# Moving a split and two elementwise instructions between steps of GpSimd's program in a selective-scan loop

## What was changed

Per unit, the four split instructions are issued after the products of steps 2, 3, 4 and 5 (before: 3, 5, 11 and 13), the `dt` instruction after that of step 6 (before: 7), and the `du` instruction after that of step 7 (before: 9). Nothing else is altered; the instructions and their number stay.

```diff
 SOFTPLUS_STEP = 6
-SPLIT_STEPS = (3, 5, 11, 13)
+SPLIT_STEPS = (2, 3, 4, 5)
@@ block.gpsimd, in the loop over units u and steps k, after the product of the step
                     if u + 1 < UNITS and k in SPLIT_STEPS:
                         pool_split(pool, u + 1, SPLIT_STEPS.index(k))
+                    if u + 1 < UNITS and k == 6:
+                        pool_dt(pool, u + 1)
                     if u + 1 < UNITS and k == 7:
-                        pool_dt(pool, u + 1)
-                    if u + 1 < UNITS and k == 9:
                         pool_du(pool, u + 1)
```

## The program it belongs to

```python
xc = _silu(conv_b + causal_conv4(xi))
dbl = xc @ x_proj_w.T                                  # 8 columns for dt, 16 for B, 16 for C
dt = softplus(dbl[..., :8] @ dt_proj_w.T + dt_proj_b)
Bm, Cm = dbl[..., 8:24], dbl[..., 24:]
dA = exp(dt[..., None] * A);  dBu = (dt * xc)[..., None] * Bm[:, :, None, :]
# over the 256 tokens, for each of 16 states:
h = dA_t * h + dBu_t;  y_t = sum over states of h * C_t
y = (y + xc * D) * silu(z);  out = y @ out_proj_w.T
```

## The kernel as it stood

| what | value |
| --- | --- |
| time, median of 3 runs (lowest to highest) | 1365.97 us (1363.49 to 1366.84) |
| profiled execution, its own time | 1368.14 us |
| its span | 1366.3 us |
| busy share of the span: PE, DVE, ACT, POOL | 74%, 76%, 66%, 69% |
| busy in the 400 us from 100 to 500: PE, DVE, ACT, POOL | 356.60, 352.19, 373.81, 350.43 us |
| granted TensorE clock from 100 to 500 us | 0.96 |
| product with the C row on POOL, L962 | 256 times, 2368 ns each |
| last split instruction on POOL, L861 | 16 times, median 1143 ns, first start at 45.9 us, last at 840.7 us |

### Its profile

The page is one execution under the profiler, slowest core; times in us unless marked ns, Lnnn a source line. Parts: engine busy times, 40 slices in busy tenths (PEclk is TensorE's granted clock), DMA queues, the critical chain, the costliest instruction groups (busy, mean ns, idle before and its releaser), DMA issues.

```text
span 1366.3 us, 17463 instructions
## 1 busy us (share of the span) xinstructions
PE 1009.7 (74%) x6154; PEld 774.5 (57%) x6154; DVE 1043.7 (76%) x1402; ACT 904.1 (66%) x1584; POOL 948.2 (69%) x511
## 2 busy tenths in 40 slices
PE   3588898898898898998988977736082554886562
PEld 1256676676666666766756766726082233575462
DVE  5098888898889989988979989988416999566511
ACT  0789999999989999999989898632032333423130
POOL 2288989989979889889879889866735233334633
PEclk9899999999999999999999999965586686898577
DMA  4722222223222222223232233430113000000114
GB/s 145 231 72 85 79 78 93 78 79 93 78 79 85 79 84 87 77 84 82 79 84 80 74 97 85 127 123 11 53 51 98 1 0 0 1 0 11 42 57 140
DMA packets 76566, 101.92 MB, mean 75 GB/s; under 512 B 7256, under 2 KB 40920, under 8 KB 76096
## 3 DMA queue, kind: packets, MB, share of 16 engines
q1 hardware_dynamic: 73408, 94.46, 23.5%
q0 software_dynamic: 3072, 6.36, 1.3%
HBM read 85.49 MB, written 15.30 MB: 74 GB/s over the span
## 4 chain that ended last, share of the span: by engine, by line
PE 38%; DVE 21%; ACT 20%; issue 9%; POOL 9%; DMA 2%; SPq 1%; POOLq 0%; DVEq 0%; ACTq 0%
PE PS L637 8%; ACT wo L795 6%; PE PS L614 6%; ACT work L811 6%; PE PS L673 4%; DVE r L1291 4%; DVE rows_out L552 3%; POOL dispatched L403 3%; POOL wi L962 2%; DVE stats L535 2%; PE PS L687 2%; PE PS L393 2%; PE PS L632 2%; DVE PS L1286 2%; PE PS L683 2%
## 5 line engine op out<-in xcount | busy, mean ns | idle before, releaser
L962 POOL TENSOR_TENSOR wi<-r,work 128x1024 f32<-128x1024 f32 x256 | 602.8, 2368 | 116.0 <-DVE r L1291 91.5
L1291 DVE TENSOR_TENSOR_SCAN r<-wo,PS 128x1024 f32<-128x1024 f32 x256 | 577.3, 2280 | 33.8 <-PE PS L614 26.3
L637 PEld LDWEIGHTS PS<-ident,wi 128*128 128x128 f32 x2048 | 245.5, 145 | 88.1 <-issue 76.7
L637 PE MATMUL PS<-ident,wi 128*128 128x128 f32 x2048 | 280.4, 282 | 3.6 <-POOL wi L962 3.6
L811 ACT ACTIVATE work<-work,bT 128x256 f32<-128x256 f32 x572 | 242.2, 496 | 0.0
L795 ACT ACTIVATE wo<-work,acols 128x510 f32<-128x510 f32 x256 | 168.1, 712 | 8.4 <-DVE r L1291 6.5
L614 PE MATMUL PS<-ident,work 128*128 128x128 f32 x1144 | 161.3, 287 | 13.6 <-DVE r L1291 11.5
L795 ACT ACTIVATE wo<-x,acols 128x510 f32<-128x510 f32 x256 | 167.8, 710 | 4.6 <-DVE r L1291 4.4
L614 PEld LDWEIGHTS PS<-ident,work 128*128 128x128 f32 x1144 | 138.0, 149 | 22.8 <-DVE r L1291 18.3
L620 PE MATMUL PS<-parts,sel 96*128 96x512 bf16 x226 | 72.0, 403 | 72.3 <-POOL parts L861 54.8
L673 PE MATMUL PS<-xT,w_misc 128*128 128x512 f32 x256 | 123.6, 609 | 2.2 <-ACT xT L572 1.7
(11 more groups left out here) (191 smaller groups left out, 1728.5 us busy)
## 6 DMA issues: line engine op xcount, KB each, us to landing
work<-c_rows SPq DMA_DIRECT2D x256, 256.0 KB, 3.2
x<-x_in SPq DMA_DIRECT2D x8, 512.0 KB, 5.3
combined<-wi SPq DMA_DIRECT2D x4, 1024.0 KB, 10.2
r<-combined SPq DMA_DIRECT2D x8, 512.0 KB, 6.2
dispatched<-wi SPq DMA_DIRECT2D x2, 1040.0 KB, 7.3
work<-dispatched SPq DMA_DIRECT2D x8, 260.0 KB, 4.2
wi<-wi_in SPq DMA_DIRECT2D x1, 2048.0 KB, 7.8
wo<-wo_in SPq DMA_DIRECT2D x1, 2048.0 KB, 13.0
```

Of the source, the lines that this page charges most:

```text
L637: last = nc.tensor.matmul(y4[:, i, h, :], hC[:, s % RING, UT * h + P * i:UT * h + P * i + P], ident[:], start=False, stop=(n == STATE - 1 ...
L962: nc.gpsimd.tensor_tensor(halves_of(hC[:, s % RING]), halves_of(hs[:, s % RING]), Cs[:, s % C_RING, :].rearrange("p (h t) -> p h t", h=1). ...
L1291: nc.vector.tensor_tensor_scan(hs[:, s % RING, way], dA[:, s % RING, way], flat(X[s % 2])[:, way], 0.0, ALU.mult, ALU.add).then_inc(sem("m ...
```

## On the chip

The edit cost 0.77% of the run time.

| | before | after |
| --- | --- | --- |
| time, median (lowest to highest) | 1365.97 us (1362.41 to 1368.74, 5 runs) | 1374.95 us (1373.62 to 1379.14, 5 runs) |
| ratio, 95% interval | | 1.0077 (1.0051 to 1.0102) |
| span of the profiled execution | 1366.3 us | 1371.8 us |
| start of the last scan (L1291) | 887.7 us | 897.1 us |
| granted TensorE clock over the span | 0.865 | 0.862 |

The kernel became slower by 9 us in the medians, 0.8% by the ratio. In the profiled executions the last scan starts 9.4 us later and the span is 5.5 us longer, so the loss arises in the scan units.

What follows compares the result with a forecast made beforehand. No engine idles long in the scan units; ScalarE's idle time, about 3.5 us of a 53 us unit, caps gains. Overlapping gains of 1.35 and 1.3 us were taken as 1.7 us a unit, 25 us: 1341 us (1322 to 1356).

Steps and rivals of the forecast that it cites:

- The wait vanishes: At the seam of two units, TensorE's 54.8 us wait for GpSimd's last split instruction goes; a ceiling, not the gain.
- VectorE's chain moves up by 1.35 us a unit: At the seam, VectorE no longer idles 1.35 us for the late input of state 0; 20 us in all.
- TensorE is freed by more, since it also runs slowly right after the wait: After the seam's wait (eight transposes in 1.92 us), TensorE gains beyond VectorE's 1.35 us, delivering x_proj and dt_proj earlier.
- ScalarE gains 1.3 us a unit at dt_proj: In the next unit, earlier dt_proj saves ScalarE's waits of 9.6 us for each of two buffers, 19.2 us.
- The strongest way to the other side: GpSimd's steps 2 to 7 need 22.5 us where 19.9 us are available; kernel slower at 1385 us, chance 0.05.
- the direct gain: At the seams, the input of state 0 in time: VectorE's 20 us, within 25 us forecast in all.

## Review

### Why the prediction was wrong

The forecast was 1341 us, 25 us faster, since TensorE's wait for the split would go; measured were 1374.95 us, 9 us slower.

**The main cause.** The change removed TensorE's wait for the split at the seam of two units, but not the idle time: TensorE goes on to the input of state 1, for which it has to wait for ScalarE, 65.1 us in 15 waits where it had waited 54.8 us for the split. During this wait or at its end its granted clock falls to one half (1.2 of 2.4 GHz), and the half clock now falls on the transposes of state 1 and on x_proj, which the next unit's preparation and the next inputs queue behind. x_proj's 64 matmuls took 48.0 us instead of 36.3, and the last scan started 9.4 us later. With TensorE kept busy through that wait by matmuls of no use (a fill), and nothing else altered, the clock stayed at 1.00 at the seams, x_proj took 30.8 us, and the changed kernel took 1347.75 us instead of 1374.95 us: 27 us under the changed kernel, 1.1% under the kernel before (ratio 0.9889, 0.985 to 0.9929).

**"The wait vanishes."** This is the step that failed. The forecast looked at what ended the wait and not at what TensorE needs next. The trace of the kernel before had it: ScalarE's scaling of state 1 (L811) ended at 532.53 us, only 2 us after the last split instruction (530.54 us), and ScalarE was busy without a gap up to there, for 7.54 us with two table loads of 1.28 us, two SiLUs, a decay and the scaling. In that seam TensorE began the transposes of state 1 at 533.20 us, so no more than 0.67 us could be won there. The changed kernel shows the same chain, 7.55 us, and TensorE idle until its end. What an engine gains by one input earlier it loses at the next one, if another engine bounds that.

**"VectorE's chain moves up by 1.35 us a unit."** The multiply of state 0 did start at once after the scan of state 15. It wasn't kept: in the same seam VectorE waited 0.74 us ahead of the scan of state 1, where it had not waited before, and 1.46 us for the input of state 2, where it had waited 0.24 us, and its wait for TensorE's transposes grew from 26.3 to 45.1 us in all.

**"TensorE is freed by more, since it also runs slowly right after the wait."** The observation was right and the use of it wrong: the slow stretch was counted as going with the wait for the split, but it goes with the idle time. In the seam at 530 us before the change it lay on work with slack (the input of state 0, a sum, part of the transposes), in which TensorE had something to do before ScalarE's next delivery anyway, and x_proj ran at the full clock, 1.88 us. So it was in eight of 14 seams (1.88 to 1.95 us); in the other six the slow stretch reached x_proj (2.25 to 3.62 us). After the change it reached x_proj in all 14, 2.65 and 3.62 us in turn once the units have settled. What this is worth shows in the kernel before by itself: its units (from one table load after the SiLUs to the next) that begin with an x_proj of 1.88 or 1.95 us last 51.04 to 51.92 us, those with 2.25 to 3.62 us 52.16 to 53.37 us. And a fill ahead of the split's wait in the old order, which took 1354.07 us, left the clock at 0.50 in ten of 14 seams but over before x_proj, which took 1.88 us in all: nine such units that can be measured last 50.93 to 51.78 us, the four at full clock 50.96 us. What the half clock costs here depends on the work that it falls on.

The Trainium skill, page "TensorE: Matmul & The Clock Gate", section "What's actually happening", describes two states of TensorE's clock, 1.2 and 2.4 GHz, the lower one after idle time, and says that "activity releases the throttle". The rows agree: 0.50 and 1.00 are the levels in these seams, and with matmuls of no use in the changed kernel's wait (1347.75 us) it stays at 1.00.

**"ScalarE gains 1.3 us a unit at dt_proj."** Its wait there stayed at 9.6 us for each buffer. TensorE came to dt_proj no earlier (22.0 us after the table load at 482.21 us, where before the change it was 20.1 us after that at 476.95 us), and ScalarE's wait for x_proj rose from 4.0 to 10.9 us.

**The strongest way to the other side.** The forecast saw a slower outcome only by GpSimd's crowded steps 2 to 7. That crowding cost nothing that can be seen: TensorE waits for GpSimd's products 4.8 us in all, 3.6 us before, and with the same GpSimd program the kernel with TensorE kept busy beat the one before.

**What the direct gain is worth.** With such fills the old order took 1354.07 us and the new one 1347.75 us, 6 us less where 25 us were forecast. This is not the direct gain alone: the new order kept the clock at 1.00 at all 14 seams, the old one, with 26.6 us of its wait left, at four. The old order's units at those four last 50.96 us, the new order's 50.56 and 50.91 us in turn; over 15 units that would be some 3 us, an estimate from these units. The two runs come from different comparisons, and the intervals of their ratios to the kernel before overlap (0.9895 to 0.9948 and 0.985 to 0.9929), so these sizes are indications.

Moving either half of the change alone made the kernel slower as well: the split 1376.04 us, `dt` and `du` 1379.17 us. Each brings the split forward, the latter because `dt` fills a gap in which GpSimd had been idle (2.54 us at one place), and shifts the wait towards state 1 (with `dt` and `du` alone 28.1 us stayed at the split and 35.6 us stood at state 1); both settle to the units of the changed kernel, 52.57 and 53.25 us in turn.

### What to carry to other kernels

Before counting a wait as a gain, read on along the engine's program to its next input and ask when that arrives: here it came 2 us later, and from the engine that is busiest. Where a wait is followed by matmuls that run at half speed, ask which work stands in that stretch; moving the wait moves the slow stretch, and here 11.7 us more in x_proj, which other engines wait for, went with a loss of 9 us although the wait aimed at was gone. To price the clock, fill the wait with matmuls of no use: that is a few lines, and here it separated 27 us from everything else. Then read the granted clock of the filled run, since a fill that is too short leaves part of the price in.

### What the runs showed of the hardware that was not expected

In the changed kernel waits of nearly the same length left x_proj with different shares of half clock: it took 2.65 us after the waits of 4.41 us and 3.62 us after those of 4.84 us, in strict turn, as the units of two kinds alternate. In the second kind the clock was at 0.50 already before the wait ended (at one seam from 591 us or earlier, with the wait's end at 592.39 us). In the changed kernel with a shorter fill (1363.52 us) TensorE idled twice at a seam, mostly for 1.0 to 1.6 us, with 1.25 us of matmuls between; the clock fell at seven seams of 14, which made x_proj slow there, and stayed at 1.00 at the other seven. Why the same program differs from seam to seam stays open. And matmuls that do nothing were worth 27 us in a kernel whose TensorE was already busy for 88% of the time (350.01 of the 400 us from 100 to 500 us).
